# A language-model tower on one core: means and inverse roots of finished rows made inside the neighbouring stages, and three of four row loads issued one block later

## The chip, the core and the metric

The kernel is one program on one core of a Trainium2 chip. Times are device microseconds of one execution; the time of a kernel is the median over its runs. The engines are TensorE (PE, with its weight loads PEld), VectorE (DVE), ScalarE (ACT), GpSimd (POOL) and SyncE (SP), which only issues DMAs here. Each engine runs its own list of instructions in order and waits on semaphores.

## The reference, cut to what matters

An activation `h` of 8 x 1024 rows with 128 columns goes through an embedding and four layers, all float32:

```
h = embed(x)
h = h + attention(layernorm(h))     # ends in its own MLP: x + gelu(layernorm(x) @ W1.T) @ W2.T
h = h + experts(layernorm(h))       # 8 experts, each takes the 1024 rows with the largest softmax weight
h = h + s4_convolution(layernorm(h))
h = h + lora_ffn(layernorm(h))      # 4 experts, gated per row
layernorm(x) = (x - mean(x)) / sqrt(var(x) + 1e-5)
```

Each `layernorm` needs the mean and the inverse root of the variance of every row, over its 128 columns. The three that this change touches are those ahead of the experts, the convolution and the last ffn.

## The kernel before

The 8192 rows lie as 64 tiles of 128 rows (partitions) by 128 columns in `H`; `mean` and `rstd` are 128 x 64 tiles, one column for each row tile. The program is a chain of stages, each a Python function with one `nc.Block()`: inside a block each engine has its own list, and at its end all engines meet (a barrier) before any goes on. The stages that matter, with their groups:

- `mlp` (16 groups of 4 tiles): in group g PE does the four up products, the transposes of group g+1 and the down products of group g-1, in this order. VectorE does `normalise(g+1)` (four `tensor_scalar`, L1124), then `add(g-1)`: H plus X2 (L1131), plus the down product from PSUM (L1133), and `bn_stats` of the four tiles (L1136), which leaves partial means and variances in `stats`. SP stores each finished group to `acc` in DRAM. `normalise` here uses `mean` and `rstd` too, of the rows ahead of the MLP.
- `row_stats` (a block of its own): seven VectorE instructions (`merge_stats`, L120 to L126) turn `stats` into `mean` and `var`, ScalarE makes exp(-0.5 ln var) after loading its table (L145, L104, L106), four VectorE instructions refine it into `rstd` (L112 to L115).
- `moe_logits` (16 groups): VectorE normalises a group into one of four buffers (L1263), PE transposes it (L1288) and multiplies with the routing weights, SP stores it to `rows`.
- `moe_select`, then `moe_experts`: GpSimd gathers rows and adds results into `acc` by indirect DMA. At the block's end SP waits for the last of these and loads the new rows back into `H`, in four quarters of 16 tiles (1 MB), each with its semaphore `s_H[c]` (L1567).
- `ssm_convolve` (4 passes of 2 batch rows, that is 16 tiles): VectorE waits for the first quarter, takes its `bn_stats` (L2501), makes mean and root (with ScalarE), normalises (L2494) and prepares the forward transform; `bn_stats` of the other quarters lie between the products of the first pass. SP loads the matrices of the inverse transform (L2416) and the weights of the last stage. In the last pass PE does only the backward products, and VectorE the eight `outputs` parts, as ScalarE copies come (L2535 to L2565), then `bn_stats` (L2569).
- `row_stats` again, then `ffn` (16 groups of 4 tiles): VectorE normalises groups 0 and 1 (L1784), copies weights (L1829 to L1835) and weighs the gates (L1792 to L1813); GpSimd widens the gates (L1864).

`attention` has the one place where GpSimd raises to a power: L554, 128 x 16, `ALU.pow`.

Of the kernel before, what the change touches and what calls it, by code (L numbers as in the profile page):

```python
# [128 lines left out]
def row_stats(nc, k, stats, mean, rstd, tag):  # L129

    with ExitStack() as ctx:
# [3 lines left out]
        with nc.Block() as block:  # L135
# [941 lines left out]
def mlp(nc, w, k, H, X2, mean, rstd, stats, acc, ssm, rt):  # L1077

    with ExitStack() as ctx:
# [14 lines left out]
        Wr, iota, Wsel = ssm["Wr"], ssm["iota"], ssm["Wsel"]  # L1094
        reset_used(nc)
        G = NT // 4
        acc_v = acc.rearrange("(n p) c -> p n c", p=P)
        with nc.Block() as block:
# [12 lines left out]
            def _(pool):  # L1111
# [3 lines left out]
                for j in range(4):  # L1115
                    nc.gpsimd.tensor_copy(Wsel[:, j, EXPERTS * j:EXPERTS * j + EXPERTS], Wr[:, :])

            @block.vector
            def _(dve):
# [8 lines left out]
                def add(g, u):  # L1128
# [6 lines left out]
                    for t in range(4):  # L1135
                        nc.vector.bn_stats(stats[:, g * 4 + t, :], H[:, g * 4 + t, :])  # L1136
# [3 lines left out]
                for g in range(G):  # L1140
# [3 lines left out]
                    aside_dve(dve, g)  # L1144
                    if g > 0:
# [87 lines left out]
def moe_logits(nc, k, H, mean, rstd, rows, rt, ssm):  # L1233

    with ExitStack() as ctx:
# [8 lines left out]
        s_xn, s_turned, s_xT, s_lg, s_b1 = (m.sem(n) for n in ("xn", "turned", "xT", "lg", "b1"))  # L1244
        s_row = [m.sem(f"row{u}") for u in range(XN)]
        rows_v = rows.rearrange("(n p) c -> p n c", p=P)
        with nc.Block() as block:
# [9 lines left out]
            def _(dve):  # L1257
# [251 lines left out]
def moe_experts(nc, w, k, rows, acc, rt, y, s_scatter, ssm, HX, LM, fwds, Kt, odd, KA, KB, dc, H, s_H, done, outer):  # L1509
# [7 lines left out]
    with ExitStack() as ctx:  # L1517
# [29 lines left out]
        with nc.Block() as block:  # L1547
            @block.sync
            def _(sp):
# [16 lines left out]
                for c in range(CHUNKS):  # L1566
                    sp.dma_start(H[:, per * c:per * c + per, :], acc_v[:, per * c:per * c + per, :]).then_inc(s_H[c], 16)  # L1567
# [179 lines left out]
def ffn(nc, w, k, H, mean, rstd, out, raw, Ar):  # L1747

    with ExitStack() as ctx:
# [25 lines left out]
        raw_t, fc2_t = po[0], po[1]  # L1775
        s_zero, s_raw, s_prep, s_M, s_Mc = (m.sem(n) for n in ("zero", "raw", "prep", "M", "Mc"))
        with nc.Block() as block:
            @block.vector
            def _(dve):
# [601 lines left out]
def ssm_convolve(nc, w, k, H, s_H, X2, mean, rstd, KA, KB, stats, fwds, load_next, next_loads):  # L2381

    with ExitStack() as ctx:
# [18 lines left out]
        head, rest = slice(0, NB * TILES), slice(NB * TILES, NT)  # L2402
        s_inv, s_xu, s_next = m.sem("inv"), m.sem("xu"), m.sem("next")
# [9 lines left out]
        with nc.Block() as block:  # L2413
            @block.sync
            def _(sp):
# [244 lines left out]
```

## Time and profile before

| | |
|---|---|
| median of 3 runs | 1484.3 us (1479.52 to 1484.93) |
| profiled execution: its time, its span | 1484.17 us, 1482.3 us |
| PE, PEld busy in the span | 86%, 67% |
| DVE, ACT, POOL busy | 68%, 44%, 26% |
| mean granted TensorE clock | 0.88 of full speed |

The span runs from the first to the last instruction; the execution's own time has 1.9 us more around it. A share of busy time is a mean over stages with different limits, so it doesn't tell what a wait in one stage is worth. That is read at the ends of the stages.

### The profile page before, as it was taken

What the parts mean: (1) busy time and instruction counts of PE and PEld (TensorE: products, weight loads), DVE (VectorE), ACT (ScalarE), POOL (GpSimd) and SP (SyncE); (2) the same over time, 40 slices, a digit from 0 to 9 for tenths busy, and PEclk for the clock granted to TensorE, in tenths of its full rate; (3) what the DMA queues carried; (4) which work ended last, traced back from release to release, by engine and by line L of the source; (5) the groups of instructions that cost most, each with busy time, mean ns of one, the idle gap of its engine ahead of it and who ended that gap; (6) DMA issues with size and microseconds to landing.
All of it is one profiled execution on the core that took longest, in us unless ns stands there. A gap on an engine that the chain in (4) does not pass through costs nothing. (4 is left out here: it accounts for less than half of the span.)

```text
span 1482.3 us, 25681 instructions
## 1 busy us (share of the span) xinstructions
PE 1268.7 (86%) x9480; PEld 1000.4 (67%) x9480; DVE 1010.6 (68%) x2255; ACT 651.6 (44%) x1208; POOL 379.3 (26%) x271
## 2 busy tenths in 40 slices
PE   7359899899899869997799959999846999985998
PEld 6337677677677746774599947877645888873554
DVE  5646877787887746546699985786128698766554
ACT  5456666665765424442899803233200100113444
POOL 0031331331331200000000038888742234220111
PEclk9879999999999969998655559889977999997999
DMA  4000000000000001114100012335553000000111
GB/s 149 17 0 2 1 2 0 0 0 0 0 0 0 1 20 29 36 36 121 18 0 0 0 44 56 71 53 127 114 101 121 1 1 1 0 0 8 36 35 36
DMA packets 60297, 45.91 MB, mean 31 GB/s; under 512 B 13811, under 2 KB 54726, under 8 KB 59206
## 3 DMA queue, kind: packets, MB, share of 16 engines
q1 hardware_dynamic: 48512, 36.33, 8.0%
q0 software_dynamic: 11264, 8.66, 4.3%
q8 instruction: 44, 0.72, 0.2%
q14 instruction: 23, 0.19, 0.0%
q10 hardware_dynamic: 454, 0.01, 0.0%
HBM read 27.94 MB, written 17.04 MB: 30 GB/s over the span
## 5 line engine op out<-in xcount | busy, mean ns | idle before, releaser
L1574 POOL DMA_INDIRECT ex_sel<-rows,moe_lists x64 | 73.3, 1145 | 335.5 <-DVE moe_lists L1609 316.6
L1365 PE MATMUL banks<-moe_W,all_LM 128*128 (+1 forms) x512 | 117.2, 424 | 13.1 <-DVE all_LM L1462 13.1
L1365 PEld LDWEIGHTS banks<-moe_W,all_LM 128*128 128x128 f32 x512 | 112.3, 332 | 14.5 <-issue 10.4
L1505 POOL DMA_INDIRECT acc<-moe_y,moe_lists x64 | 107.5, 1680 | 24.9 <-issue 18.6
L2438 PE MATMUL banks<-sc_YF,sc_inv 128*128 128x256 f32 x448 | 101.4, 388 | 5.1 <-ACT all_HX L2469 5.1
L2438 PEld LDWEIGHTS banks<-sc_YF,sc_inv 128*128 128x128 f32 x448 | 87.3, 195 | 18.6 <-issue 6.2
L669 ACT COPY at_pm<-banks 32x128 f32<-32x128 f32 (+1 forms) x192 | 56.5, 295 | 81.5 <-PE banks L837 79.7
L2469 ACT COPY all_HX<-banks 128x512 f32<-128x512 f32 x32 | 17.9, 591 | 160.6 <-DVE all_stats L2569 104.7
L1019 DVE TENSOR_TENSOR at_pm<-banks,at_see 128x768 f32<-128x768 f32 x64 | 58.3, 952 | 41.8 <-PE banks L837 41.8
L837 PE MATMUL banks<-at_qc,at_kc 32*128 32x128 f32 x1280 | 78.6, 292 | 8.6 <-DVE at_pm L1019 3.5
L837 PEld LDWEIGHTS banks<-at_qc,at_kc 32*128 32x128 f32 x1280 | 63.3, 187 | 30.6 <-DVE at_pm L1019 14.3
L2478 POOL TENSOR_TENSOR sc_YF<-sc_T 128x256 f32<-128x256 f32 x32 | 30.8, 963 | 151.0 <-DVE sc_T L2526 151.0
L1700 PE MATMUL banks<-ex_selT,ex_W 128*128 128x512 f32 x128 | 68.5, 696 | 0.6 <-issue 0.6
L1709 PE MATMUL banks<-ex_W,ex_hid 128*128 128x128 f32 x512 | 67.6, 275 | 0.0
L1161 ACT ACTIVATE mlp_hid<-banks 128x512 f32<-128x512 f32 x64 | 38.2, 597 | 64.8 <-PE banks L1184 64.8
L1709 PEld LDWEIGHTS banks<-ex_W,ex_hid 128*128 128x128 f32 x512 | 62.9, 192 | 3.8 <-issue 3.8
L1656 ACT COPY ex_selT<-banks 128x512 f32<-128x512 f32 x16 | 9.2, 587 | 126.1 <-PE banks L1689 126.1
L1915 PE MATMUL banks<-ff_xT,all_fc1T 128*128 128x512 f32 x128 | 62.2, 609 | 0.0
L1184 PE MATMUL banks<-mlp_hT,all_W1T 128*128 128x512 f32 x128 | 60.6, 618 | 1.7 <-ACT mlp_hT L1153 1.7
L1191 PE MATMUL banks<-all_W2T,mlp_hid 128*128 128x128 f32 x512 | 59.6, 275 | 0.0
L1877 ACT ACTIVATE ff_hid<-banks 128x512 f32<-128x512 f32 x64 | 38.1, 597 | 47.1 <-PE banks L1915 47.1
L1191 PEld LDWEIGHTS banks<-all_W2T,mlp_hid 128*128 128x128 f32 x512 | 58.4, 192 | 0.5 <-issue 0.5
(507 smaller groups left out, 3113.7 us busy)
## 6 DMA issues: line engine op xcount, KB each, us to landing
tok_tok<-in_x SPq DMA_DIRECT2D x4, 1024.0 KB, 8.8
acc<-all_HX SPq DMA_DIRECT2D x16, 256.0 KB, 2.3
rows<-rl_xn SPq DMA_DIRECT2D x16, 256.0 KB, 2.4
ex_W<-in_L_ffn_W SPq DMA_DIRECT2D x16, 256.0 KB
out<-ff_yo SPq DMA_DIRECT2D x16, 256.0 KB, 2.2
all_LM<-in_c_fwd SPq DMA_DIRECT2D x1, 2816.0 KB, 16.2
sc_inv<-in_c_inv SPq DMA_DIRECT2D x1, 2816.0 KB, 14.4
ex_sel<-rows,moe_lists POOLq DMA_INDIRECT x64, 2.7
```

Source lines behind the costliest of these rows:

```text
L669: ins = nc.scalar.copy(pm[0][r, :, c], PS[r, 0:HEADS, c])
L837: ins = mm(PS[:, h, P * (l - lo):P * (l - lo) + P], kc[r, l, P * g:P * g + P], qc[r, l, P * g:P * g + P], start=True, stop=True, skip_grou ...
L1019: TT(pm[1][:, h0:h1, :], PS[:, h0:h1, 0:(hi - lo) * P], see[:, P * lo:P * hi].unsqueeze(1).broadcast_to([P, h1 - h0, (hi - lo) * P]), ALU. ...
L1184: nc.tensor.matmul(pf[(4 * g + f) % NFREE][:, :], k["W1T"][:, P * f:P * f + P], hT[u][:, :], start=True, stop=True).then_inc(s_up, 1)
L1191: ins = nc.tensor.matmul(po[u][:, t, :], hid[u][:, f, P * t:P * t + P], k["W2T"][:, f, :], start=(f == 0), stop=(f == 3), skip_group_check ...
L1365: ins = nc.tensor.matmul(ps[u][:, q, :], R[u][:, P * q:P * q + P], W2[:, i * 4 + u, :, :].rearrange("p a b -> p (a b)"), start=True, stop= ...
L1505: nc.gpsimd.indirect_dma_start(acc, bass.IndirectOffsetOnAxis(ap=lists[:, e, c:c + 1], axis=0), y[e % 2][:, c, :], None, compute_op=ALU.ad ...
L1574: nc.gpsimd.indirect_dma_start(sel[e % 2][:, c, :], None, rows, bass.IndirectOffsetOnAxis(ap=lists[:, e, c:c + 1], axis=0)).then_inc(s_gat ...
L1700: nc.tensor.matmul(pf[j % 3][:, :], W1[u][:, P * f:P * f + P], selT[h][:, :], start=True, stop=True).then_inc(s_up, 1)
L1709: nc.tensor.matmul(po[h][:, t, :], hid[h][:, f, P * t:P * t + P], W2[u][:, f, :], start=(f == 0), stop=False, skip_group_check=True)
L1915: nc.tensor.matmul(pf[e % 2][:, :], k["fc1T"][:, e, :], xT[u][:, :], start=True, stop=True).then_inc(s_fc1, 1)
L2438: ins = nc.tensor.matmul(pz[j % 4][:, W_ * h:W_ * h + W_], inv[:, at[c, h] + mat, :], YF[:, c, src, :], start=(n == 0), stop=(n == 2 * len ...
```

## The change

Both `row_stats` blocks behind `mlp` and behind `ssm_convolve` are gone (the one ahead of `mlp` stays). Their work is done for the first 48 row tiles (`FIRST`) inside the stage that finishes them, and for the last 16 (`LAST`) inside the stage that follows. VectorE makes mean and variance as before; the inverse root is one GpSimd instruction, var to the power -0.5 (`pool_root`), in place of ScalarE's two and VectorE's four. And of the four loads of `H` only the first is issued in the block of the experts; the other three come first on SP's list in the convolution's block.

```diff
+FIRST, LAST = slice(0, 3 * NT // 4), slice(3 * NT // 4, NT)
+
+def pool_root(nc, k, rstd, var):
+    n = rstd.shape[1]
+    return nc.gpsimd.tensor_tensor(rstd, var, k["neg_half"][:, 0:1].broadcast_to([P, n]), ALU.pow)
...
@@ mlp, GpSimd, behind its last copy
+                pool.wait_ge(s_var, 1)
+                pool_root(nc, k, rstd[:, FIRST], var[:, FIRST])
@@ mlp, VectorE
                     aside_dve(dve, g)
+                    if g == 3 * G // 4 + 1:
+                        dve.wait_ge(s_stat, 3 * G // 4)
+                        merge_stats(nc, Steps(dve, s_dve4), stats[:, FIRST, :], mean[:, FIRST], sq[:, FIRST], var[:, FIRST]).then_inc(s_var, 1)
                     if g > 0:
                         add(g - 1, 1 - u)
@@ moe_logits, VectorE
                 for g in range(GROUPS):
+                    if g == 4:
+                        merge_stats(nc, Steps(dve, s_dve4), stats[:, LAST, :], mean[:, LAST], sq[:, LAST], var[:, LAST]).then_inc(s_var, 1)
+                    if g == 3 * GROUPS // 4:
+                        dve.wait_ge(s_root, 1)
                     normalise(g)
...
+            @block.gpsimd
+            def _(pool):
+                pool.wait_ge(s_var, 1)
+                pool_root(nc, k, rstd[:, LAST], var[:, LAST]).then_inc(s_root, 1)
@@ moe_experts, SP
                 sp.wait_ge(s_scatter[1], ADDS * EXPERTS // 2)
-                for c in range(CHUNKS):
-                    sp.dma_start(H[:, per * c:per * c + per, :], acc_v[:, per * c:per * c + per, :]).then_inc(s_H[c], 16)
+                sp.dma_start(H[:, 0:per, :], acc_v[:, 0:per, :]).then_inc(s_H[0], 16)
@@ ssm_convolve, SP
+                for c in range(1, CHUNKS):
+                    part = slice(NT // CHUNKS * c, NT // CHUNKS * (c + 1))
+                    sp.dma_start(H[:, part, :], acc_v[:, part, :]).then_inc(s_H[c], 16)
                 sp.dma_start(inv[:, :, :], w["c_inv"]).then_inc(s_inv, 16)
@@ ssm_convolve, GpSimd, behind its last product
+                pool.wait_ge(s_var, 3)
+                pool_root(nc, k, rstd[:, FIRST], var[:, FIRST])
@@ ssm_convolve, VectorE, ahead of the last pass's outputs
+                dve.wait_ge(s_h, BATCH // NB - 1)
+                variances(FIRST)
                 s3 = Steps(dve, s_dve3, BATCH // NB - 1, 5)
@@ ffn, VectorE
                 keep_rest()
+                merge_stats(nc, Steps(dve, s_dve4), stats[:, LAST, :], mean[:, LAST], sq[:, LAST], var[:, LAST]).then_inc(s_var, 1)
                 logits(0, 0)
...
+                    if isinstance(g, int) and g == 3:
+                        dve.wait_ge(s_root, 1)
@@ ffn, GpSimd, ahead of its loop
+                pool.wait_ge(s_var, 1)
+                pool_root(nc, k, rstd[:, LAST], var[:, LAST]).then_inc(s_root, 1)
@@ tower
-                row_stats(nc, k, stats, mean, rstd, "st_moe")
...
-        row_stats(nc, k, stats, mean, rstd, "st_ffn")
```

What this does to the lists is shown at three places. The first is VectorE in `mlp`, from `normalise(14)` (in group 13) to `normalise(15)`; before:

```order
L1124 TENSOR_SCALAR mlp_xn<-all_HX,all_mean,all_rstd 128x128 x4
L1131 TENSOR_TENSOR all_HX<-all_HX 128x512
L1133 TENSOR_TENSOR all_HX<-all_HX,banks 128x512
L1136 BN_STATS all_stats<-all_HX 128x6 x4
L1124 TENSOR_SCALAR mlp_xn<-all_HX,all_mean,all_rstd 128x128 x4
```

The same place with the change (line numbers have moved on by 13):

```order
L1137 TENSOR_SCALAR mlp_xn<-all_HX,all_mean,all_rstd 128x128 x4
L120 TENSOR_TENSOR all_mean<-all_stats 128x48
L121 TENSOR_TENSOR mlp_sq<-all_stats 128x48
L122 TENSOR_TENSOR mlp_var<-all_stats 128x48
L123 TENSOR_SCALAR all_mean<-all_mean 128x48
L124 TENSOR_SCALAR mlp_var<-mlp_var 128x48
L125 TENSOR_TENSOR mlp_sq<-mlp_sq 128x48
L126 SCALAR_TENSOR_TENSOR mlp_var<-mlp_sq,mlp_var 128x48
L1144 TENSOR_TENSOR all_HX<-all_HX 128x512
L1146 TENSOR_TENSOR all_HX<-all_HX,banks 128x512
L1149 BN_STATS all_stats<-all_HX 128x6 x4
L1137 TENSOR_SCALAR mlp_xn<-all_HX,all_mean,all_rstd 128x128 x4
```

The seven instructions of the merge stand between two normalisations, and GpSimd's power of 48 columns may start when the last of them (L126) is done, so it runs beside the rows under it. The second place is VectorE at the start of `moe_logits` (`rl_` names); before, from the end of the block that goes:

```order
L114 TENSOR_SCALAR st_moe_sq<-st_moe_sq 128x64
L115 TENSOR_TENSOR all_rstd<-all_rstd,st_moe_sq 128x64
L135 UNCONDITIONAL_BRANCH
L1256 UNCONDITIONAL_BRANCH
L1263 TENSOR_SCALAR rl_xn<-all_HX,all_mean,all_rstd 128x128 x64
```

With the change, from the end of `mlp`:

```order
L1109 UNCONDITIONAL_BRANCH
L1274 UNCONDITIONAL_BRANCH
L1281 TENSOR_SCALAR rl_xn<-all_HX,all_mean,all_rstd 128x128 x16
L120 TENSOR_TENSOR all_mean<-all_stats 128x16
L121 TENSOR_TENSOR rl_sq<-all_stats 128x16
L122 TENSOR_TENSOR rl_var<-all_stats 128x16
L123 TENSOR_SCALAR all_mean<-all_mean 128x16
L124 TENSOR_SCALAR rl_var<-rl_var 128x16
L125 TENSOR_TENSOR rl_sq<-rl_sq 128x16
L126 SCALAR_TENSOR_TENSOR rl_var<-rl_sq,rl_var 128x16
L1281 TENSOR_SCALAR rl_xn<-all_HX,all_mean,all_rstd 128x128 x48
```

Eleven instructions on 64 columns and a barrier stood ahead of the first normalisation; now seven on 16 columns stand behind the fourth group. The end of the convolution and the start of `ffn` change in the same way. The third place is SP at the end of `moe_experts` (`fin`, `all_HX<-acc` are the loads); before:

```order
L1564 DMA all_LM<-in_c_fwd 128x5632
L1567 DMA all_HX<-acc 128x16x128 x4
L1547 UNCONDITIONAL_BRANCH
L2414 UNCONDITIONAL_BRANCH
L2416 DMA sc_inv<-in_c_inv 128x5632
```

With the change:

```order
L1591 DMA all_LM<-in_c_fwd 128x5632
L1593 DMA all_HX<-acc 128x16x128
L1574 UNCONDITIONAL_BRANCH
L2448 UNCONDITIONAL_BRANCH
L2452 DMA all_HX<-acc 128x16x128 x3
L2453 DMA sc_inv<-in_c_inv 128x5632
```

The two branches are the block's end; three loads have moved from ahead of it to behind it, and `inv` still comes after all four.

## Rows read from the trace of the kernel before

**Rows 1.** Windows: the length, each engine's busy time, then clock, DMA share, GB/s.

```profile
550.00:674.00 124.00, 123.00 (x713) 89.13 (x712) 62.49 (x179) 51.66 (x83) 0.56 (x4) 0.98 0.14 38
```

**Rows 2.** Timeline, end of mlp and start of the logits: start, length, engine, line.

```profile
677.90 0.27 DVE L120 TENSOR_TENSOR all_mean<-all_stats 128x64 f32<-128x64 f32 x1 [1.95 <-PEq L1098]
...
679.02 0.23 DVE L126 SCALAR_TENSOR_TENSOR st_moe_var<-st_moe_sq,st_moe_var 128x64 f32<-128x64 f32 x1
...
681.37 6.25 DVE L1263 TENSOR_SCALAR rl_xn<-all_HX,all_mean,all_rstd 128x128 f32<-128x128 f32 x24 [0.54 <-PEq L135]
...
690.50 0.66 PE L1288 MATMUL banks<-all_ident,rl_xn 128*128 128x128 f32 x4
```

**Rows 3.** Timeline, end of the experts and start of the convolution.

```profile
1099.62 10.08 SPq L1567 DMA_DIRECT2D all_HX<-acc  x4
...
1101.58 0.28 DVE L2376 COPY all_HX<-banks 1x128 f32<-1x128 f32 x1
...
1110.39 3.19 DVE L2501 BATCH_NORM_STATS2 all_stats<-all_HX 128x6 f32<-128x128 f32 x16 [8.53 <-PEq L1547]
```

**Rows 4.** Line 1567, the four loads: from issue to landing.

```profile
DMA to landing us min/median/max: 6.8/10.0/11.4
```

**Rows 5.** Line 1547, the block's end of the experts: ns, start.

```profile
L1547 POOLq DRAIN  x1: 16193/16193/16193, 1086.0 to 1086.0; - x1
```

**Rows 6.** Timeline, start of the block ahead of ffn, and of ffn.

```profile
1344.47 0.28 DVE L120 TENSOR_TENSOR all_mean<-all_stats 128x64 f32<-128x64 f32 x1 [0.63 <-DVEq L2413]
...
1347.96 1.11 DVE L1784 TENSOR_SCALAR ff_xn<-all_HX,all_mean,all_rstd 128x128 f32<-128x128 f32 x4 [0.55 <-PEq L135]
...
1351.13 0.69 DVE L1835 COPY ff_fc2T<-banks 128x512 f32<-128x512 f32 x1 [0.73 <-PE banks L1952]
...
1353.09 0.17 DVE L1792 TENSOR_REDUCE ff_t<-banks 128x4 f32<-128x16 f32 x1 [1.27 <-PE banks L1921]
...
1357.31 1.04 POOL L1864 TENSOR_TENSOR ff_wide<-ff_ex,all_ones 128x512 f32<-128x512 f32 x1 [8.84 <-DVE ff_ex L1813]
```

**Rows 7.** Line 554, GpSimd's power in attention: ns min, median, max, first and last start.

```profile
L554 POOL TENSOR_TENSOR at_root<-at_ssv,at_half x8: 2898/2899/2943, 90.8 to 465.1; 128x16 f32<-128x16 f32 x8
```

**Rows 8.** Timeline, VectorE, groups 13 and 14 of mlp.

```profile
650.40 1.10 DVE L1124 TENSOR_SCALAR mlp_xn<-all_HX,all_mean,all_rstd 128x128 f32<-128x128 f32 x4
...
656.33 0.69 DVE L1133 TENSOR_TENSOR all_HX<-all_HX,banks 128x512 f32<-128x512 f32 x1 [4.23 <-PE banks L1191]
...
657.84 1.10 DVE L1124 TENSOR_SCALAR mlp_xn<-all_HX,all_mean,all_rstd 128x128 f32<-128x128 f32 x4
```

**Rows 9.** Timeline, PE, group 14 of mlp: the transposes of group 15.

```profile
659.50 0.60 PE L1177 MATMUL banks<-all_ident,mlp_xn 128*128 128x128 f32 x4
```

**Rows 10.** Timeline, attention: VectorE and GpSimd at the same time.

```profile
158.07 4.36 POOL L560 TENSOR_TENSOR at_xm<-at_q,at_k 128x1024 f32<-128x1024 f32 x1
...
161.75 1.77 DVE L934 TENSOR_TENSOR at_dv<-at_dv,at_rg 128x1024 f32<-128x1024 f32 x1
162.39 2.98 POOL L563 TENSOR_TENSOR at_qin<-at_q,at_pw 128x1024 f32<-128x1024 f32 x1
163.44 2.75 DVE L950 SCALAR_TENSOR_TENSOR at_xm<-at_q,at_pw,at_k 128x768 f32<-128x768 f32 x1
```

**Rows 11.** Groups of VectorE by form, 710 to 720 us: busy, mean ns.

```profile
L1433 DVE TENSOR_SCALAR rs_below<-banks,rs_mxb 128x512 f32<-128x512 f32 x1 | 0.8, 751 | 0.0
...
L1439 DVE TENSOR_SCALAR rs_expo<-rs_expo,rs_inv 128x512 f32<-128x512 f32 x1 | 0.5, 485 | 0.0
```

**Rows 12.** Timeline, VectorE, last pass of the convolution.

```profile
1322.36 0.69 DVE L2539 TENSOR_TENSOR all_HX<-all_HX 128x512 f32<-128x512 f32 x1 [4.42 <-ACT all_HX L2469]
...
1332.65 0.69 DVE L2550 TENSOR_TENSOR sc_F<-all_HX 128x512 f32<-128x512 f32 x1 [2.16 <-ACT all_HX L2469]
```

**Rows 13.** Windows, columns as in group 1: around two idle stretches of PE.

```profile
682.00:688.00 6.00, 5.46 (x16) 2.69 (x17) 5.74 (x23) 1.30 (x3) 0.00 (x0) 0.50 0.70 198
...
1101.00:1102.00 1.00, 0.00 (x0) 0.00 (x0) 0.56 (x2) 0.23 (x2) 0.00 (x0) 0.60 0.67 68
```

More of the change, by code:

```diff
@@ L1094, in mlp @@
         Wr, iota, Wsel = ssm["Wr"], ssm["iota"], ssm["Wsel"]
+        var, sq = m.sb("var", [P, NT]), m.sb("sq", [P, NT])
+        s_var, s_dve4, s_stat = m.sem("var"), m.sem("dve4"), m.sem("stat")
         reset_used(nc)
@@ L1135, in add @@
                     for t in range(4):
-                        nc.vector.bn_stats(stats[:, g * 4 + t, :], H[:, g * 4 + t, :])
+                        ins = nc.vector.bn_stats(stats[:, g * 4 + t, :], H[:, g * 4 + t, :])
+                    ins.then_inc(s_stat, 1)
                     st.close()
@@ L1230, in route_buffers, with moe_logits @@
             "b1": m.sb("b1", [P, EXPERTS * 4])}
-def moe_logits(nc, k, H, mean, rstd, rows, rt, ssm):
+def moe_logits(nc, k, H, mean, rstd, stats, rows, rt, ssm):
     with ExitStack() as ctx:
@@ L1243, in moe_logits @@
         pb1 = m.ps()
-        s_xn, s_turned, s_xT, s_lg, s_b1 = (m.sem(n) for n in ("xn", "turned", "xT", "lg", "b1"))
+        var, sq = m.sb("var", [P, NT]), m.sb("sq", [P, NT])
+        s_xn, s_turned, s_xT, s_lg, s_b1, s_var, s_root, s_dve4 = (m.sem(n) for n in ("xn", "turned", "xT", "lg", "b1", "var", "root", "dve4"))
         s_row = [m.sem(f"row{u}") for u in range(XN)]
@@ L1744, in load_ffn_inputs, with ffn @@
     sp.dma_start(Ar[:, :, :], w["L1_ffn_lora_A"].rearrange("e h r -> h e r")).then_inc(s_in, 16)
-def ffn(nc, w, k, H, mean, rstd, out, raw, Ar):
+def ffn(nc, w, k, H, mean, rstd, stats, out, raw, Ar):
     with ExitStack() as ctx:
@@ L1775, in ffn @@
         raw_t, fc2_t = po[0], po[1]
+        var, sq = m.sb("var", [P, NT]), m.sb("sq", [P, NT])
+        s_var, s_root, s_dve4 = m.sem("var"), m.sem("root"), m.sem("dve4")
         s_zero, s_raw, s_prep, s_M, s_Mc = (m.sem(n) for n in ("zero", "raw", "prep", "M", "Mc"))
@@ L2378, in ssm_spectrum, with ssm_convolve @@
     return on_pe, on_act, fold, keep
-def ssm_convolve(nc, w, k, H, s_H, X2, mean, rstd, KA, KB, stats, fwds, load_next, next_loads):
+def ssm_convolve(nc, w, k, H, acc, s_H, X2, mean, rstd, KA, KB, stats, fwds, load_next, next_loads):
     with ExitStack() as ctx:
@@ L2402, in ssm_convolve @@
         head, rest = slice(0, NB * TILES), slice(NB * TILES, NT)
+        acc_v = acc.rearrange("(n p) c -> p n c", p=P)
         s_inv, s_xu, s_next = m.sem("inv"), m.sem("xu"), m.sem("next")
@@ L2631, in tower @@
                 mlp(nc, w, k, H, X2, mean, rstd, stats, acc, ssm, rt)
-                row_stats(nc, k, stats, mean, rstd, "st_moe")
-                moe_logits(nc, k, H, mean, rstd, rows, rt, ssm)
+                moe_logits(nc, k, H, mean, rstd, stats, rows, rt, ssm)
             moe_select(nc, w, k, rows, rt, ssm, HX, LM)
@@ L2638, in tower @@
         raw, Ar = ffn_inputs(m)
-        ssm_convolve(nc, w, k, H, s_H, X2, mean, rstd, KA, KB, stats, fwds, lambda sp, sem: load_ffn_inputs(sp, w, raw, Ar, sem), FFN_LOADS)
-        row_stats(nc, k, stats, mean, rstd, "st_ffn")
-        ffn(nc, w, k, H, mean, rstd, out, raw, Ar)
+        ssm_convolve(nc, w, k, H, acc, s_H, X2, mean, rstd, KA, KB, stats, fwds, lambda sp, sem: load_ffn_inputs(sp, w, raw, Ar, sem), FFN_LOADS)
+        ffn(nc, w, k, H, mean, rstd, stats, out, raw, Ar)
 def kernel(**inputs):
```

## The prediction

> **What bounds the kernel now.** I read the windows first, to see which engine fills a stage, and then the timeline at each stage's two ends. Inside the MLP PE is busy 123.0 of 124 us, the granted clock is 0.98 and VectorE is busy 62 us [rows 1]. So work that is added to VectorE there costs nothing unless it makes PE wait. At the three stage ends that the change touches PE stands still and the others wait for a chain on VectorE and SP, so what is cut from that chain comes off the end nearly one for one.
>
> **What it removes.** *Ahead of the logits.* Mean and root of all rows begin at 677.90 and the first normalisation at 681.37 [rows 2]. With the change the block of the logits begins where the other one did, and its first instruction is that normalisation: 681.37 - 677.90 = **3.47 us**. What stands ahead of 677.90 (the last store of the MLP, the barrier) stays.
>
> *Ahead of the last ffn.* The same two places are 1344.47 and 1347.96 [rows 6]: **3.49 us**. The table load of ScalarE in each of these blocks lay beside VectorE's work and counts for nothing by itself.
>
> *Ahead of the convolution.* VectorE has finished its part at 1101.58 + 0.28 = 1101.86 and then sits for 8.53 us for the block's end; what holds that end is SP, whose four loads take from 1099.62 to 1109.70 to issue [rows 3]. With one load only, the next to end is GpSimd's drain, at 1086.0 + 16.2 = 1102.2 [rows 5]; the block would end at about 1102.5. VectorE then waits for the first quarter of `H`, which it did not have to before. The four landings took 6.8, 10.0 and 11.4 us at least, in the median and at most [rows 4]. The four go one behind the other down one queue, so I give the first quarter the least: it lands at 1099.62 + 6.8 = 1106.4, and `bn_stats` starts there and not at 1110.39: **3.9 us**, with a few hundredths for the wait. The bounds are 0 (the first quarter lands as late as VectorE started before) and 1110.39 - 1102.5 = 7.9 (it has landed by the block's end). The other three quarters are issued from about 1102.5, while the first is still moving, so I take the stream of data as unbroken. They and the inverse matrices behind them on SP's queue are wanted only after the first forward products, tens of us later.
>
> Removed together: 3.47 + 3.49 + 3.9 = 10.9 us.
>
> **What it adds.** *Four merges on VectorE.* On 64 columns one takes from 677.90 to 679.02 + 0.23 = 1.35 us [rows 2], which is my upper bound for 48 or 16. In the MLP it stands after `normalise(14)`, ahead of an idle time of 4.23 us [rows 8]. In the convolution it stands ahead of the last outputs, with 4.42 us of waiting behind the first of them [rows 12]. In the logits it stands behind four normalised groups; VectorE ran 24 normalisations (six groups) without a pause by 687.6, and PE takes up the fifth group only at 690.50 [rows 2], so a delay of 1.35 is covered threefold. In the ffn it falls into the 1.27 us between 1351.82 and 1353.09 [rows 6]. All four at 0; without the cover each would cost its 1.0 to 1.35.
>
> *Four powers on GpSimd.* The only one that the trace shows takes 2.90 us for 16 columns, eight times within 0.05 [rows 7]. For 48 columns I bound it by 2.9 (all of it fixed) and 8.7 (all of it by column). A GpSimd product of 1024 columns takes 4.36 us [rows 10], so the 2.9 is the power's own work and goes by column: 8.7. GpSimd has nothing else to do in the MLP and at the convolution's end, and all of these end long before their results are wanted (in the ffn, where it stands ahead of the first widening, at about 1352.9 + 2.9 = 1355.8, against 1357.31 [rows 6]).
>
> *What the power does to VectorE.* This is the term that decides. In attention a GpSimd product runs from 158.07 to 162.43; a VectorE product with both inputs in SBUF is begun at 161.75 and ends at 163.52, 1.1 us after GpSimd's end. GpSimd's next is begun at 162.39 and ends at 165.37, and the VectorE instruction begun at 163.44 ends at 166.19, 0.8 us after that [rows 10]. The two take turns, and the one that comes second stands still until the first is through. The normalisations read one input only, but run at double rate from SBUF: on 512 columns a `tensor_scalar` takes 751 ns with its input in PSUM and 485 with it in SBUF [rows 11]. I take it that they need what GpSimd holds, as the double rate has to come from somewhere.
>
> In the MLP the 48-column power can begin when the merge is done, at 651.4 + 1.2 = 652.6. VectorE's next (H plus X2, two inputs, 0.6 us) comes first, so the power runs from 653.2 to 661.9. The PSUM addition at 656.33 reads only one input from SBUF and goes on. But `normalise(15)`, at 657.84 [rows 8], waits until 661.9 and ends 1.1 later, at 663.0. PE wants it at 659.50 [rows 9] and has no other work that may go ahead in its list: **+3.5 us**. The bounds are 0 (a power does not hold VectorE, or takes less than 4.6 us) and 5.2 (it comes ahead of H plus X2). The other three powers meet cover: in the logits merge and power together bring the fifth group 3.9 to 4.2 us later, and VectorE had it ready at 686.6, 3.9 ahead of PE [rows 2], so this costs 0 to 0.3; in the convolution a hold from 1317.4 to 1326 leaves 6.5 us until ScalarE's last copy lets VectorE go on at 1332.65 [rows 12], for seven instructions of at most 0.7; in the ffn the weighing may start 0.4 late, and is not what PE waits for next.
>
> The Trainium skill, "SBUF — State Buffer", section "Who interferes with whom", says that VectorE and GpSimd share one port pair as an exclusive lock for the whole instruction, and that a `tensor_scalar` in its two-port mode needs it. By that rule any GpSimd instruction that reads SBUF holds it, a power too, and the sum has the 3.5; by the rows alone, which show products and no power beside a double-rate instruction, it may be 0. The trace agrees for products (4.36 us held whole).
>
> **The sum.** The profiled execution took 1484.17 us (its span 1482.3 and 1.9 around it), which is 0.1 from the median, so the sum may stand for it: 1484.17 - 10.9 + 3.5 = **1476.8 us**.
>
> **The rivals.**
> *A. The power doesn't hold the normalisation.* For it: no row shows a power beside such an instruction, and its time is arithmetic more than reading. Against it: GpSimd's products hold VectorE to their end. Then 1473.3.
>
> *B. It holds it, and TensorE's clock falls.* PE would stand still for 3.5 us in a stretch at 2.4 GHz. In the us from 1101, with PE idle, the granted clock fell (mean 0.60), and after the idle time ahead of the logits PE worked the whole of 682 to 688 at 0.50, or 1.2 GHz [rows 13]. Six such us in a full stage lose three: 1479.8. Against it: 3.5 us is short, and no row shows a full stage broken for so long and no longer.
>
> *C. The change does not start the convolution earlier*, since the first quarter is not the one with the 6.8, or new pauses between the loads delay it: the 3.9 is gone, 1480.7.
>
> *D. Slower: a 48-column power takes far more than three times 16* (its second operand is one column read over and over, which the one in attention is not). With a length p the MLP loses p - 5.2, and at the convolution's end VectorE's seven instructions come late by p - 10.4 once p is above that. The gain is used up at 2p - 15.6 = 10.9, p = 13.3; from p = 17 on the kernel is over 0.5% slower (at p = 20: 14.8 + 9.6 - 10.9 = 13.5 more, so 1497.7). Only the eight rows of 2.90 speak against it.
>
> **How the numbers follow.** I give the forecast 0.44, A 0.25, B 0.19, C 0.07, D 0.05. The forecast's own range is 1475 to 1478.5, from the power's 2.9 s that may hold a fixed part and from its turn against H plus X2. The range 1472 to 1481 takes in A with a first quarter that lands 1.5 us sooner, B and C. A measurement of this kernel can tell about 0.5% from no change, 7.4 us, so 1476.9 is the border. Faster by more: all of A and half of the forecast, 0.47. Within: the other half, B and C, 0.48. Slower by more: D, 0.05.
>
> **What would show it.** In the profile after: the first normalisation of the logits follows the MLP's last barrier at once, as the merge does before; so does the one of the ffn; the first `bn_stats` of the convolution waits for a DMA and not for the block, at about 7 us after the first load's issue. In the MLP the power's row reads about 9 us, the four `normalise(15)` rows stretch over some 5 us, and the transposes of group 15 have 3.5 us of idle time ahead of them, put down to VectorE. If that idle time is missing, A holds; if the clock reads 0.5 behind it, B. A power of 3 us or of 15 would make the forecast wrong, and so would a merge that PE waits for.

## The result and the profile after

The changed kernel takes 1472.28 us (median of 6 runs, 1469.29 to 1479.0), the kernel before 1484.62 in the runs beside it: a ratio of 0.992 (0.99 to 0.9939). The profiled execution is 1470.96 us with a span of 1469.2. That is 12.3 us less by the medians (9.1 to 14.8 by the interval), 13.1 by the two spans; the prediction had 1476.8 and a range of 1472 to 1481.

The spans can be cut at landmarks that both traces have (starts of rows, us):

| stretch | before | after | gain |
|---|---|---|---|
| start to the last `bn_stats` of attention | 540.93 | 542.20 | -1.27 |
| from there to the last `bn_stats` of the MLP | 134.15 | 134.12 | 0.03 |
| from there to the first normalisation of the logits | 6.29 | 2.82 | **3.47** |
| from there to the first load of `H` | 418.25 | 417.68 | 0.57 |
| from there to the first `bn_stats` of the convolution | 10.77 | 6.56 | **4.21** |
| from there to the `bn_stats` of its third pass | 201.28 | 200.47 | 0.81 |
| from there to the `bn_stats` of its last pass | 28.98 | 27.30 | 1.68 |
| from there to the first normalisation of the ffn | 7.31 | 3.52 | **3.79** |
| from there to the end | 134.34 | 134.53 | -0.19 |

The bold rows are the three places where the change cuts a chain, 11.47 us together, which lies inside the interval of the medians. The MLP, where the forecast saw a loss, is as long as before.

The MLP in the timeline of the changed kernel, from the merge to the transposes of the last group (start, length, engine, line; idle time in brackets):

```profile
653.66 0.21 DVE L126 SCALAR_TENSOR_TENSOR mlp_var<-mlp_sq,mlp_var 128x48 f32<-128x48 f32 x1
...
653.79 0.69 DVE L1144 TENSOR_TENSOR all_HX<-all_HX 128x512 f32<-128x512 f32 x1
653.95 8.39 POOL L156 TENSOR_TENSOR all_rstd<-mlp_var,all_neg_half 128x48 f32<-128x48 f32 x1 [96.07 <-DVE mlp_var L126]
...
659.09 1.10 DVE L1137 TENSOR_SCALAR mlp_xn<-all_HX,all_mean,all_rstd 128x128 f32<-128x128 f32 x4
...
660.10 0.68 DVE L1144 TENSOR_TENSOR all_HX<-all_HX 128x512 f32<-128x512 f32 x1
...
660.74 0.60 PE L1194 MATMUL banks<-all_ident,mlp_xn 128*128 128x128 f32 x4
```

The power runs from 653.95 to 662.34, 8.39 us of the 8.7 forecast. `normalise(15)` stands in the middle of it and takes the 1.10 us that it took before [rows 8]; so does the addition with both inputs in SBUF behind it, 0.68. PE's transposes carry no idle time in brackets, as in [rows 9]. VectorE was not held. The addition at 653.79, which is under way when the power starts, has its old length too.

The end of the MLP and the logits:

```profile
676.32 0.87 DVE L1149 BATCH_NORM_STATS2 all_stats<-all_HX 128x6 f32<-128x128 f32 x4
679.14 4.19 DVE L1281 TENSOR_SCALAR rl_xn<-all_HX,all_mean,all_rstd 128x128 f32<-128x128 f32 x16 [1.95 <-PEq L1109]
...
684.11 3.17 DVE L1281 TENSOR_SCALAR rl_xn<-all_HX,all_mean,all_rstd 128x128 f32<-128x128 f32 x12
684.27 2.93 POOL L156 TENSOR_TENSOR all_rstd<-rl_var,all_neg_half 128x16 f32<-128x16 f32 x1 [21.93 <-DVE rl_var L126]
...
688.48 0.66 PE L1315 MATMUL banks<-all_ident,rl_xn 128*128 128x128 f32 x4
```

The normalisation has the same 1.95 us of idle time ahead of it, for the barrier, that the merge had before [rows 2]. Beside the power twelve normalisations take 3.17 us, 0.26 each, as the sixteen ahead of them (4.19). PE's row at 688.48 is the one at 690.50 in [rows 2].

The end of the experts and the start of the convolution:

```profile
1096.82 0.84 SPq L1593 DMA_DIRECT2D all_HX<-acc  x1
...
1099.63 0.28 DVE L2409 COPY all_HX<-banks 1x128 f32<-1x128 f32 x1
1100.49 7.61 SPq L2452 DMA_DIRECT2D all_HX<-acc  x3
1103.38 3.19 DVE L2540 BATCH_NORM_STATS2 all_stats<-all_HX 128x6 f32<-128x128 f32 x16 [3.47 <-DMA all_HX<-acc]
```

SP is through with its part after one issue of 0.84 us and not after 10.08 [rows 3]. The 8.53 us of waiting for the block have become 3.47 us of waiting for a DMA: 6.56 us after its issue the first quarter is there.

The convolution's last pass and the ffn:

```profile
1303.85 3.76 DVE L2608 BATCH_NORM_STATS2 all_stats<-all_HX  x16 [0.26 <-DVE all_HX L2604]
...
1308.95 8.47 POOL L156 TENSOR_TENSOR all_rstd<-sc_var,all_neg_half 128x48 f32<-128x48 f32 x1 [5.97 <-DVE sc_var L126]
1309.43 0.76 DVE L2575 TENSOR_TENSOR all_HX<-all_HX 128x512 f32<-128x512 f32 x1
...
1312.86 0.69 DVE L2578 TENSOR_TENSOR all_HX<-all_HX 128x512 f32<-128x512 f32 x1 [2.67 <-ACT all_HX L2506]
...
1334.67 1.11 DVE L1812 TENSOR_SCALAR ff_xn<-all_HX,all_mean,all_rstd 128x128 f32<-128x128 f32 x4 [0.33 <-PEq L2447]
...
1339.22 0.17 DVE L126 SCALAR_TENSOR_TENSOR ff_var<-ff_sq,ff_var 128x16 f32<-128x16 f32 x1
...
1339.48 2.90 POOL L156 TENSOR_TENSOR all_rstd<-ff_var,all_neg_half 128x16 f32<-128x16 f32 x1 [4.35 <-DVE ff_var L126]
...
1339.80 0.17 DVE L1820 TENSOR_REDUCE ff_t<-banks 128x4 f32<-128x16 f32 x1 [0.41 <-PE banks L1954]
```

Of VectorE's additions of two SBUF inputs, the one just behind the power's start takes 0.76 us, and those after it the 0.69 that they take in [rows 12]; VectorE still waits for ScalarE's copies between them (2.67). In the ffn 0.41 us of the 1.27 [rows 6] are left behind the merge.

One difference in the table has nothing to do with a wait that the change cuts. The last pass's backward products begin after 2.2 us without work on PE in both traces. The windows around that point, before:

```profile
1316.00:1318.00 2.00, 1.73 (x4) 1.50 (x5) 1.29 (x2) 1.59 (x4) 0.00 (x0) 0.56 0.03 8
1318.00:1320.00 2.00, 2.00 (x7) 1.59 (x7) 0.00 (x0) 0.00 (x0) 0.00 (x0) 0.59 0.00 0
```

and after:

```profile
1308.00:1310.00 2.00, 1.55 (x7) 1.43 (x8) 1.93 (x8) 1.77 (x4) 1.05 (x1) 1.00 0.03 8
1310.00:1312.00 2.00, 2.00 (x11) 1.74 (x11) 0.19 (x1) 0.00 (x0) 2.00 (x1) 1.00 0.00 0
```

The column behind the five engines is the granted clock: 0.56 and 0.59 before, 1.00 after, which is the 1.68 us of the table.

### The profile page after: what moved, and what is told of

Read it like the earlier page. It is cut to its first block and busy times, and to the rows that moved or that the text cites. A ratio compares the mean times of both kernels' runs of the same rounds, so it can differ in the third digit from the quotient of the medians.

```text
span 1469.2 us, 25662 instructions
## 1 busy us (share of the span) xinstructions
PE 1272.3 (87%) x9480; PEld 1002.6 (68%) x9480; DVE 1010.5 (69%) x2261; ACT 648.0 (44%) x1202; POOL 402.2 (27%) x275
## 5 line engine op out<-in xcount | busy, mean ns | idle before, releaser
L1392 PE MATMUL banks<-moe_W,all_LM 128*128 (+1 forms) x512 | 117.2, 424 | 13.1 <-DVE all_LM L1489 13.1
```

The source lines that it names most:

```text
L1392: ins = nc.tensor.matmul(ps[u][:, q, :], R[u][:, P * q:P * q + P], W2[:, i * 4 + u, :, :].rearrange("p a b -> p (a b)"), start=True, stop= ...
```

## The experiments

Two theories stood after this. **The power holds nothing**: VectorE works beside it at full length, and the forecast's loss does not exist. **The forecast's rule**: what GpSimd reads holds VectorE's double-rate work, and the trace of the changed kernel only happens not to show it. Besides, each of the three gains had to be shown by itself, and the 1.68 us of clock explained. "Before" was run beside each group.

### The parts one by one

`e1_loads_only`: the loads alone are moved, the blocks of means and roots stay.

```diff
-                for c in range(CHUNKS):
-                    sp.dma_start(H[:, per * c:per * c + per, :], acc_v[:, per * c:per * c + per, :]).then_inc(s_H[c], 16)
+                sp.dma_start(H[:, 0:per, :], acc_v[:, 0:per, :]).then_inc(s_H[0], 16)
```

> Three of the four loads issued by the convolution, all else as before. Theory (the blocks' changeover waited for four issues): the first bn_stats of the convolution stands 4.2 us nearer to the first load's issue than before, and the time is 4 us under before. Rival (the load's landing or the transform sets the start): 0. On the extra 1.7 us in the convolution's last pass, where the granted clock was 0.56 to 0.59 for 4 us before and 1.00 after: if it comes from the merge and the power beside it, the low stretch is still here; if from where the pass lies in time, it may be gone.

Measured: 1479.6 against 1484.36 us, ratio 0.9971 (0.9956 to 0.9986), so 4.8 us by the medians. The first `bn_stats` stands 6.45 us behind the first issue (1103.21, 1109.66), where it was 10.77: 4.3 at the place. The last pass took 27.30 us, with no merge or power in it.

`e2_roots_only`: the changed kernel with the diff above reversed.

> The roots as in the change, all four loads back with the experts. Theory (parts add up, powers cost nothing): 7.0 us under before from the two blocks (3.5 each), and 8.7 if the low clock of the last pass goes with the work beside it. Rival (the load's part gives all that was measured, the roots' gains are eaten by a held VectorE): within 3 us of before.

Measured: 1477.92, ratio 0.9961 (0.9943 to 0.9979), 6.4 us less; the two blocks' 7.0 lie inside the interval, the rival's 3 at its edge. The convolution's first `bn_stats` is back at 10.55 us behind the first issue.

`e3_logits_only` and `e4_ffn_only`: of that, only the block ahead of the logits, or only the one ahead of the ffn, is gone.

> Only the block ahead of the logits is gone. Theory (power doesn't hold VectorE): from the MLP's last bn_stats to the first normalisation of the logits 3.5 us less than before, PE in the MLP's last quarter without idle time, 3.5 us under before, less about 0.2 of lower clock. The forecast's step (power holds the normalisation): idle PE of 3.5 us in that quarter, 0 gained. Low clock in the convolution's last pass: there, if the merge and power beside it removed it.

> Only the block ahead of the last feed-forward part is gone. Theory: 3.5 us less between the convolution's last bn_stats and the feed-forward's first normalisation; with the low clock of the last pass gone too, if the work beside it removes that, 5.2 us under before. Rival for that stretch (where it lies in time decides): 3.5 us, with the low stretch still there since nothing ahead has moved.

Measured: 1480.94, ratio 0.9981 (0.9964 to 0.9998), 3.4 us less; and 1478.42, ratio 0.9967 (0.9952 to 0.9982), 5.9 us less. At the places: 2.82 us from `bn_stats` to the normalisation of the logits (676.94, 679.76), a gain of 3.47, with no idle time on PE in the MLP's last quarter; 3.52 us ahead of the ffn (1336.61, 1340.13), a gain of 3.79. The last pass took 27.30 us in both.

So each of the three gains is there by itself at its place. The medians agree with that within their intervals, which are some 2.5 us to either side; they can't add up the parts more finely. And the low clock of the last pass is absent in `e1` and `e3` too, which have no merge or power there: the work beside it did not remove it.

### What GpSimd does to VectorE

`e6_pow_twice`: the suspected cost doubled, in the same place.

```diff
                 pool_root(nc, k, rstd[:, FIRST], var[:, FIRST])
+                pool_root(nc, k, sq[:, FIRST], var[:, FIRST])
```

> As the change, with the 48-column power in the MLP done twice (the second into a tile that is not read again), 16.8 us of GpSimd in place of 8.4. Theory (a power holds nothing): VectorE's four kinds of rows in that stretch (normalisation 1.10, addition 0.69, bn_stats 0.87 us) keep their durations and their idle times; span as the changed kernel's within 1 us. The forecast's step (the power holds VectorE for its length): the additions wait for both, 10 us or more longer.

Measured: 1471.5, ratio 0.9915 (0.9881 to 0.9948). Its timeline:

```profile
651.86 8.39 POOL L156 TENSOR_TENSOR all_rstd<-mlp_var,all_neg_half 128x48 f32<-128x48 f32 x1 [96.05 <-DVE mlp_var L126]
...
656.98 1.10 DVE L1138 TENSOR_SCALAR mlp_xn<-all_HX,all_mean,all_rstd 128x128 f32<-128x128 f32 x4
...
658.00 0.68 DVE L1145 TENSOR_TENSOR all_HX<-all_HX 128x512 f32<-128x512 f32 x1
...
660.22 7.99 POOL L156 TENSOR_TENSOR mlp_sq<-mlp_var,all_neg_half 128x48 f32<-128x48 f32 x1
...
664.43 0.67 DVE L1145 TENSOR_TENSOR all_HX<-all_HX 128x512 f32<-128x512 f32 x1
```

Sixteen microseconds of power, and every VectorE row beside it has its old length. The second power, at whose start VectorE stands idle, takes 7.99 us and not 8.39. (The low clock of the last pass is back here, 28.98 us, with merge and power there.)

`e5_product_beside`: does a product, which does hold VectorE in attention [rows 10], hold the normalisation? A product on a scratch tile is put ahead of the power.

```diff
+                nc.gpsimd.tensor_tensor(scr[:, :], scr[:, :], scr[:, :], ALU.mult)
                 pool_root(nc, k, rstd[:, FIRST], var[:, FIRST])
```

> As the change, with a GpSimd product of 2560 columns on a scratch tile put ahead of the 48-column power in the MLP (and one memset of that tile at the block's start). By the convolution's 0.83 us for 256 columns it runs some 8.3 us, from where the power started, 5 us ahead of the last normalisation of the MLP; the power then ends 8 us later, still inside the block. Theory (a product that streams two operands holds VectorE's work, the power doesn't): normalise(15) or the additions beside it wait, the matrix engine sits idle up to 3.3 us there, and the span is up to 4 us longer than the changed kernel's. Rival (VectorE's work in this stage is not held by anything GpSimd does): no idle row, same span within 1 us.

Measured: 1474.3, ratio 0.9938 (0.9915 to 0.9961). It does not answer the question, since the product was shorter than expected:

```profile
655.70 4.83 POOL L1134 TENSOR_TENSOR mlp_scr<-mlp_scr 128x2560 f32<-128x2560 f32 x1 [93.86 <-DVE mlp_var L126]
...
660.50 8.01 POOL L157 TENSOR_TENSOR all_rstd<-mlp_var,all_neg_half 128x48 f32<-128x48 f32 x1
...
660.83 1.10 DVE L1143 TENSOR_SCALAR mlp_xn<-all_HX,all_mean,all_rstd 128x128 f32<-128x128 f32 x4
```

It was over at 660.53, 0.3 us ahead of the normalisation, and what ran beside that was once more a power (8.01), which did not hold it (1.10). So the product was made longer, with two different operands:

`e9_long_product`

```diff
+                nc.gpsimd.tensor_tensor(scr[:, 0, :], scr[:, 0, :], scr[:, 1, :], ALU.mult).then_inc(s_scr, 1)
+                pool.wait_ge(s_scr, 2)
+                nc.gpsimd.tensor_tensor(scr[:, 0, :], scr[:, 0, :], scr[:, 1, :], ALU.mult).then_inc(s_scr, 1)
+                pool.wait_ge(s_scr, 3)
+                nc.gpsimd.tensor_tensor(scr[:, 0, :], scr[:, 0, :], scr[:, 1, :], ALU.mult)
                 pool_root(nc, k, rstd[:, FIRST], var[:, FIRST])
```

> As the change, with three GpSimd products of two scratch operands, 1536 columns each, ahead of the 48-column power in the MLP, so that VectorE's last normalisation (from SBUF, one input) and the addition behind it (two inputs in SBUF) fall beside them. Theory A (a product holds neither; the turns taken in attention came from somewhere else): rows of 1.10 and 0.69 us at their old places, span as the changed kernel's within 1 us. Theory B (products hold VectorE's addition of two SBUF inputs, and not the normalisation): the addition is up to 3 us long, the normalisation 1.1, no idle time on the matrix engine ahead of the transposes. Theory C (a product holds the normalisation too, so the forecast's step would have been right of a product): normalisation rows up to 3 us longer, and the matrix engine idle ahead of its transposes.

Measured: 1480.66, ratio 0.9969 (0.9953 to 0.9986), against 0.9918 (0.9892 to 0.9944) for the changed kernel run beside it. Its timeline:

```profile
656.76 0.69 DVE L1154 TENSOR_TENSOR all_HX<-all_HX 128x512 f32<-128x512 f32 x1
656.92 3.82 POOL L1134 TENSOR_TENSOR mlp_scr<-mlp_scr 128x1536 f32<-128x1536 f32 x1 [93.47 <-DVE mlp_var L126]
...
660.82 3.44 POOL L1136 TENSOR_TENSOR mlp_scr<-mlp_scr 128x1536 f32<-128x1536 f32 x1
...
661.26 0.87 DVE L1159 BATCH_NORM_STATS2 all_stats<-all_HX 128x6 f32<-128x128 f32 x4
...
662.05 6.30 DVE L1147 TENSOR_SCALAR mlp_xn<-all_HX,all_mean,all_rstd 128x128 f32<-128x128 f32 x4
...
664.34 3.42 POOL L1138 TENSOR_TENSOR mlp_scr<-mlp_scr 128x1536 f32<-128x1536 f32 x1
667.72 8.01 POOL L157 TENSOR_TENSOR all_rstd<-mlp_var,all_neg_half 128x48 f32<-128x48 f32 x1
668.27 0.68 DVE L1154 TENSOR_TENSOR all_HX<-all_HX 128x512 f32<-128x512 f32 x1
...
668.41 0.68 PE L1204 MATMUL banks<-all_ident,mlp_xn 128*128 128x128 f32 x4 [4.54 <-DVE mlp_xn L1147]
```

This is the picture that the prediction drew for the power: `normalise(15)` takes 6.30 us in place of 1.10, and PE has 4.54 us of idle time ahead of the transposes, put down to VectorE. Theory C holds; the stretch is 5.2 us and not the 3 expected, since two products hold it, one behind the other. The four instructions of `normalise(15)` seen two by two, on VectorE alone:

```profile
662.05 5.79 DVE L1147 TENSOR_SCALAR mlp_xn<-all_HX,all_mean,all_rstd 128x128 f32<-128x128 f32 x2
667.76 0.59 DVE L1147 TENSOR_SCALAR mlp_xn<-all_HX,all_mean,all_rstd 128x128 f32<-128x128 f32 x2
```

Two of them beside the products take 5.79 us, the other two, beside the power that starts at 667.72, 0.59. `bn_stats` at 661.26, with one SBUF input, is not held (0.87). The power that follows lets the addition through at once (0.68). PE's clock fell behind the gap, as rival B had it:

```profile
668.00:674.00 6.00, 5.59 (x36) 5.60 (x37) 0.95 (x3) 0.78 (x1) 6.00 (x1) 0.72 0.00 0
...
670.00:672.00 2.00, 2.00 (x11) 2.00 (x11) 0.00 (x0) 0.00 (x0) 2.00 (x1) 0.50 0.00 0
```

From attention's last `bn_stats` (545.13) to the MLP's (685.67) this kernel takes 140.54 us, 6.42 more than the changed one: 4.54 are PE's idle time, and 6 us at a granted clock of 0.72 in place of 1.00 lose another 1.7 (an estimate from the first of these two rows).

### The cover, and the load

`e7_no_cover`: means and roots of all 64 columns by the same instructions at the start of the logits, with nothing beside them.

```diff
+                merge_stats(nc, Steps(dve, s_dve4), stats[:, :, :], mean[:, :], sq[:, :], var[:, :]).then_inc(s_var, 1)
+                dve.wait_ge(s_root, 1)
                 for g in range(GROUPS):
...
+                pool_root(nc, k, rstd[:, :], var[:, :]).then_inc(s_root, 1)
```

> As the change, but the MLP makes no means or roots: all 64 columns are merged and raised at the start of the logits, ahead of the first normalisation, with no block of their own. Theory (the merges and powers are free only because other work covers them; 0.172 us a column from 2.90 us for 16 and 8.39 us for 48): the first normalisation stands 1.2 us of merge and 11.1 us of power and two hand-overs of 0.1 to 0.2 us later than in the changed kernel, 12.6 us, and the time is 12.6 us above it, so about that of before. Rival (the gain was the block's two changeovers, the root itself costs little): 2 to 4 us above the changed kernel.

Measured: 1486.63, ratio 1.0016 (0.9998 to 1.0035): the whole gain is gone. In the logits:

```profile
678.45 0.23 DVE L126 SCALAR_TENSOR_TENSOR rl_var<-rl_sq,rl_var 128x64 f32<-128x64 f32 x1
678.75 10.53 POOL L156 TENSOR_TENSOR all_rstd<-rl_var,all_neg_half 128x64 f32<-128x64 f32 x1 [122.68 <-DVE rl_var L126]
689.32 7.27 DVE L1276 TENSOR_SCALAR rl_xn<-all_HX,all_mean,all_rstd 128x128 f32<-128x128 f32 x28 [10.65 <-POOL all_rstd L156]
```

From the merge's start (677.31) to the normalisation are 12.0 us, of 12.6 expected. Without its cover the power alone costs three times the 3.47 us of the block that it replaces.

`e8_half_first`: the one load that is still waited for, in halves.

```diff
-                sp.dma_start(H[:, 0:per, :], acc_v[:, 0:per, :]).then_inc(s_H[0], 16)
+                sp.dma_start(H[:, 0:per // 2, :], acc_v[:, 0:per // 2, :]).then_inc(s_H[0], 16)
+                sp.dma_start(H[:, per // 2:per, :], acc_v[:, per // 2:per, :]).then_inc(s_H[CHUNKS], 16)
```

> As the change, with the convolution's first load cut in two of 8 tiles each, and the first 8 bn_stats waiting for the first alone. Theory (the convolution's first bn_stats waits for a landing, 6.5 us after the issue): if the first half lands 1 to 2 us sooner, the stats end 0.7 to 1.6 us sooner, and so does all after. Rival (the landing is mostly fixed time, or the second issue of 0.84 us holds the changeover of the blocks): 0, or up to 0.8 us later.

Measured: 1473.43, ratio 0.9927 (0.9904 to 0.995), no difference from the changed kernel that this can tell. At the place:

```profile
1099.17 0.40 SPq L1593 DMA_DIRECT2D all_HX<-acc  x1
...
1103.36 1.65 DVE L2553 BATCH_NORM_STATS2 all_stats<-all_HX 128x6 f32<-128x128 f32 x8 [1.01 <-DMA all_HX<-acc]
1105.23 1.65 DVE L2541 BATCH_NORM_STATS2 all_stats<-all_HX 128x6 f32<-128x128 f32 x8 [0.23 <-DMA all_HX<-acc]
```

From the first issue to the end of the sixteen `bn_stats` are 7.71 us, where the changed kernel has 9.75: 2.0 gained, a little more than expected. The medians do not resolve it.

### The fourth block, and the same kernel again

`e10_no_blocks`: `e8_half_first`, and the block ahead of the MLP taken apart in the same way.

```diff
-        row_stats(nc, k, stats, mean, rstd, "st_mlp")
+                            if last:
+                                dve.wait_ge(S["stat"], BATCH - 1)
+                                merge_stats(nc, Steps(dve, S["dveV"]), stats[:, SEVEN, :], mean[:, SEVEN], msq[:, SEVEN], mvar[:, SEVEN]).then_inc(S["var"], 1)
...
+                    if g == 0:
+                        merge_stats(nc, Steps(dve, s_dve5), stats[:, EIGHTH, :], mean[:, EIGHTH], sq[:, EIGHTH], var[:, EIGHTH]).then_inc(s_early, 1)
```

`SEVEN` are the 56 columns of seven sequences, merged in attention during the last one, `EIGHTH` the other 8, merged in the MLP; a power on GpSimd follows each.

> As e8_half_first, and the block ahead of the MLP gone in the same way: means and roots of seven of the eight sequences made in attention beside the last one, those of the eighth in the MLP. Theory (a block of means and roots costs 3.5 us wherever it stands, and a covered power nothing): from the last bn_stats of attention to the first normalisation of the MLP 3.5 us less, and the time 3.5 us under e8_half_first, 5 to 6 under the changed kernel. Rival (the start of the MLP waits for something else, its loads or the activation table): 0.

`e11_again`: the changed kernel.

> The changed kernel itself, beside e10_no_blocks on one chip. Theory: 12 us under before, with the convolution's last pass at full clock again, as in every kernel here but before. Rival for that pass (a low stretch comes and goes by chance): 1.7 us more between the last pass's two rows of bn_stats (29.0 and not 27.3 us).

Measured: `e10` 1475.27, ratio 0.9934 (0.9909 to 0.9959), and `e11` 1473.99, ratio 0.9918 (0.9892 to 0.9944). The gain at the place is there: from attention's last `bn_stats` (544.97) to the first normalisation of the MLP (546.94) are 1.97 us, where the changed kernel has 5.42. It was given back in places that the edit does not touch. In the selection of the experts' rows each turn of a loop waits longer ahead of its first comparison, behind VectorE's own last instruction; the sums over 15 turns, first of the changed kernel, then of `e10_no_blocks`:

```profile
  DVE rs_cand L1476: 5.6, 15
```

```profile
  DVE rs_cand L1491: 9.4, 15
```

That is 3.8 us (5.6 stands in the trace before and in every run above too, but for 6.0 in `e7`). From the first gather to the first load of `H` are 228.95 us and not 225.86. And the convolution's last pass took 28.94 us, with the granted clock at 0.50 in it; in `e11_again` 27.30 (the expectation's "every kernel here but before" overlooked `e6`).

`e12_no_blocks_shifted`: the loop moved by eight VectorE instructions.

```diff
+                                for j in range(8):
+                                    nc.vector.memset(pad[:, j:j + 1], 0.0)
```

> As e10_no_blocks, with eight VectorE fills of one column behind the merge in attention, which read and change nothing else: they move all later VectorE instructions by eight places. In e10_no_blocks VectorE stood 0.64 us, not 0.38, ahead of the first comparison of each turn of the selection's loop, behind its own instruction, 3.8 us in 15 turns. Theory (where the loop lies in VectorE's instructions decides): the wait is 0.38 again, the selection takes 161.7 us and not 165.5, and the time is 3.8 us under e10_no_blocks, some 3.5 under the changed kernel. Rival (the missing block itself makes the selection slower): 0.64 and 165.5 still. Low stretch at the start of the convolution's last pass: there or not, by chance, with 27.3 or 29.0 us between its rows of bn_stats.

Measured: 1470.24, ratio 0.9928 (0.9906 to 0.995). The loop's waits:

```profile
  DVE rs_cand L1493: 7.8, 15
```

Neither value that was expected: 0.52 us a turn on average, between the two. The missing block alone does not fix the loop's time: with eight fills more it is another. That the fills move the loop's place among the instructions may be the reason, but one profiled execution of each does not show it, and what else has a part is open. From the first gather to the first load are 227.02 us, and the last pass took 28.97. None of these versions is shown to be faster than the changed kernel.

## Why the prediction was right, and where it was not

**The number.** 1472.28 lies 0.28 us inside the stated range, and that is no merit of the forecast's mechanism: the range was drawn to take in rival A, which had a chance of 0.25. The forecast's own 1476.8, with its 1475 to 1478.5, was too slow, above even the slow end of the measured interval (0.9939 of 1484.62, 1475.6). Three of its four terms were right, the fourth was not.

**The two blocks** came out as worked out: 3.47 of 3.47 and 3.79 of 3.49 us. The 0.30 is the barrier ahead of the block: 0.63 us there before [rows 6], 0.33 ahead of the normalisation now.

**The loads**: 4.2 of 3.9, since the first quarter took 6.5 us to land and not 6.8, and VectorE's wait was for the DMA, as forecast. The block's end came 3.7 us behind the first issue, 2.9 forecast, which did not matter.

**Merges and powers under cover** cost nothing, and the 48-column power is 8.39 us of 8.7. The price goes by columns, some 0.16 us each and 0.36 fixed (worked out from 2.90 for 16 and 10.53 for 64 in `e7`), which gives 7.99 for 48; the other 0.4 are taken up below. `e7` shows what the cover is worth.

**The step that failed is "What the power does to VectorE", the +3.5 us in the MLP.** It measured 0: the MLP is 134.12 us long, 134.15 before. The first half of the step was right, and `e9` shows it: a GpSimd product of two SBUF operands stops `normalise(15)`, although that reads one input only, and PE with it; the clock falls too, and 6.4 us are lost. The second half, that a power behaves as a product, was an inference from rows that show no power, and it is false: `e6` runs two of them beside every kind of VectorE row in that stage, and none is longer. The Trainium skill, "SBUF — State Buffer", section "Who interferes with whom", gave the rule of an exclusive lock for the whole instruction of whichever engine issues first, and says that a VectorE instruction with at most one SBUF input, outside the two-port modes, does not contend. The traces agree with it for products against a `tensor_scalar` (6.30 us in place of 1.10) and in that `bn_stats` is not held (0.87); for the power they do not (1.10, 0.68). Rival A was what happened, and its 1473.3 is 1.0 from the median.

The traces say more of where the power differs. At its start it does wait: with a VectorE addition of two SBUF inputs under way it takes 8.39 us in the MLP and 8.47 in the convolution, and without one 7.99 (`e6`, the second) and 8.01 (`e5`, `e9`). The first of the three equal products in `e9` shows the same 0.4 us, 3.82 against 3.44 and 3.42, beside the addition at 656.76. And the addition just behind the power's start in the convolution is 0.07 longer (0.76). So the power takes its turn with VectorE too, but only for a moment, and the 8 us after that hold nothing. At the products' pace (3.42 us for 1536 columns) 48 columns are read in about 0.1 us, an estimate; that the few columns, and not the operation, set the hold would fit this, but no run varies the two apart.

The step also rested on a row that was read too simply, the 4.36 us of a product of 1024 columns [rows 10]. More of the same place in the trace before:

```profile
155.72 2.40 POOL L558 TENSOR_TENSOR at_dk<-at_k,at_rpw 128x1024 f32<-128x1024 f32 x1 [13.17 <-ACT at_k L614]
...
157.20 3.07 DVE L959 TENSOR_TENSOR_SCAN at_z<-at_pw,at_k 128x1024 f32<-128x1024 f32 x1
```

A VectorE scan of two SBUF inputs is under way until 160.27 when that product starts at 158.07; from there to the product's end are 2.16 us, and the product ahead of it, of 1024 columns too, with no such row under way at its start, takes 2.40. So about half of the 4.36 fits a wait of GpSimd for VectorE: the product was not "held whole" against VectorE for 4.36 us, and its own work is about half as long as the prediction took it to be.

**What the sum did not have**: 2.5 us (0.81 and 1.68) in the convolution, where the profiled execution of the kernel before had a lower clock: in its last pass as shown, and in the first products, 0.76 from 1130 to 1134 against 0.96 from 1123 to 1127 after, each 20 us behind the first `bn_stats`. The last pass takes 27.30 us in the changed kernel both times it was profiled and in eight of the others, and 28.94 to 28.98 before and in `e6`, `e10` and `e12`; the stretch up to the third pass is the longest in these same four (201.3 to 201.4 us, 200.5 at most in the others). Each length is seen with merge and power in it, and each without. So this is no effect of the edit's work there. What decides it is open. It is part of why the two spans differ by 13.1 and the three places by 11.5, and it is not counted as a gain of the change.

## What to carry to other kernels

Where a stage ends in a short chain on one engine between two barriers, look for the part of its input that is finished earlier: three quarters made in the stage ahead, the last made in the stage behind, took 3.5 us off at each place, and a slow instruction on an idle engine is free as long as its cover is longer than itself and it holds nothing of what it runs beside (the products of `e9` did). A stage whose end waits only for SP's issues can hand all but the first load to the next stage. Before you charge an engine with holding another, find a row of that very operation beside that very neighbour, or make one: a product and a power on the same engine behave differently.

## What was not expected of the hardware

- A GpSimd power over 128 x 48 leaves VectorE's additions from SBUF (0.68 us) and normalisations (1.10) as they are, but for 0.07 us on one addition right behind its start; two products of 1536 columns stretch four normalisations from 1.10 to 6.30 us.
- The other way round, a power or a product that starts while VectorE adds two SBUF operands is itself some 0.4 us longer (8.39 against 7.99, 3.82 against 3.43).
- The power takes 1.63 us for 8 columns (`e10`; 1.74 in `e12`), 2.90 for 16, 7.99 for 48, 9.26 for 56 (`e10`, `e12`) and 10.53 for 64.
- After one and the same idle time of 2.2 us on PE the clock is full in some programs and at 0.50 for some 3 us in others.
- The selection of the experts' rows, which no edit touched, took 161.7 us in the changed kernel, 163.9 in `e12` and 165.5 in `e10`, from its first transpose to the gather behind it; between the last two programs only eight fills of one column differ, far ahead of it.
- The first 540 us, the same in most of these kernels, vary by more than what the change brings at one place: attention's last `bn_stats` stands at 542.20 and 547.06 in two profiled executions of the changed kernel. A gain of a few us is better read between two landmarks than from the span.
